# A DLRM tower in one core: NOT layers and the pairs' first layer as 2x2 block products from seven block products

### Which function is being tuned?

```python
# B = 512 rows, 8 fields, H = 1024; e[b, f] = tbl_f[ids[b, f]]
# not_idx = [2, 3]; and_pairs = [[0, 1], [2, 3]]; or_pairs = [[4, 5]]   (inputs of the kernel)
x_not = jnp.take(field_vectors, not_idx, axis=1)
t = jnp.tanh(jax.nn.relu(x_not @ Wn1 + bn1) @ Wn2 + bn2)
iv = field_vectors.at[:, not_idx, :].set(t)

def pair_fuse(pairs, W1, b1, W2, b2):
    v = jnp.concatenate([jnp.take(iv, pairs[:, 0], axis=1), jnp.take(iv, pairs[:, 1], axis=1)], axis=-1)
    return jax.nn.relu(v @ W1 + b1) @ W2 + b2
and_out = pair_fuse(and_pairs, Wa1, ba1, Wa2, ba2)
or_out = pair_fuse(or_pairs, Wo1, bo1, Wo2, bo2)
...
sum_res = and_out.sum(axis=1) + or_out.sum(axis=1) + jnp.einsum('bfh,f->bh', iv, remaining)
z = sum_res / count
h = jnp.maximum(jnp.concatenate([z, dense_ctx], axis=1) @ W_top1 + b_top1, 0.0)
h = jnp.maximum(h @ W_top2 + b_top2, 0.0)
y = h @ W_top3
```

### What does the change do?

Each of NOT1, NOT2 and the pairs' first layer (whose two halves become one layer of K = 2048) is taken as a 2x2 block product: the weight is split in two along K and in two along the output features, the batch in two halves of 256 rows; the moving operand of 512 columns holds 256 rows of two fields (or pairs). Seven block products with sums of weight blocks and of operand blocks take the place of eight (the form with U2 and U3 as shared partial sums). The operands are prepared in units of four tiles (128x2048). A slot is one weight chunk (24 matmuls); there are 93 slots, made from 109 loads of raw chunks, with five raw buffers and three pairs of high and low parts. VectorE makes the weight sums, the operand sums T1 to T4, the low parts, and two kinds of additions on results; ScalarE makes the high parts, copies partial sums and applies the functions. The NOT results go to DRAM, a block of 2x128 rows at a time, and are gathered from there into the pair and OR elements. The reading of rows for the rest sum now lies behind the pair layer, and the first tiles go by field pairs. OR, the second layers and the top have the same matmuls as before.

The diff, cut to its core (the new file's lines; blank ones left out):

```diff
-NOT1, NOT2, AND_A, AND_B, OR, SUM, TOPA, TOPB, CHUNKS = 0, 8, 16, 24, 32, 48, 64, 68, 69
+P1, P2, P3, P4, P5, P6, P7 = range(1, 8)
+NOT1, NOT2, AND = range(3)
+HALVES = (1, 1, 2)
+BANKS_X = (4, 0, 4)
+BANKS_Y = (0, 4, 0)
+B11, B12, B21, B22 = C11, C12, C21, C22 = range(4)
+UNITS_IN = 3
+W_SLOTS = 3
+RAW = 5
+def schedule():
+    slots, chunks = [], []
+    def load(*several):
+        chunks.extend(several)
+        return tuple(range(len(chunks) - len(several), len(chunks)))
+    unit = 0
+    for stage, base in ((NOT1, W_NOT1), (NOT2, W_NOT2), (AND, W_AND)):
+        halves = HALVES[stage]
+        def block(row, col, h, c):
+            return base + (2 * row + c) * 2 * halves + col * halves + h
+        for kinds in ((P1,), (P2,), (P6, P5), (P7,), (P4,), (P3,)):
+            for h in range(halves):
+                for c in range(2):
+                    for n, kind in enumerate(kinds):
+                        a11, a12, a21, a22 = (block(row, col, h, c) for row in range(2) for col in range(2))
+                        loads = {P1: (a11,), P2: (a12,), P6: (a22, a11, a21), P5: (), P7: (a21, a11), P4: (a22,),
+                                 P3: (a12,)}[kind]
+                        slots.append(Slot(stage, kind, h, c, unit + n, load(*loads)))
+                unit += len(kinds)
+    first_or = len(slots)
+    for u in range(4):
+        for c in range(4):
+            slots.append(Slot(None, None, u, c, unit + u, load(W_OR + 4 * c + u)))
+    for n in range(W_SUM, CHUNKS):
+        slots.append(Slot(None, None, 0, 0, None, load(n)))
+    begins, ends = {}, {}
+    for q, s in enumerate(slots):
+        begins.setdefault(s.unit, q)
+        ends[s.unit] = q
+    return slots, chunks, begins, ends, first_or
...
+NAMES = {1: ("B11", "B21", "T2", "T1", "T3", "T4", "B22"),
+         2: ("B11", "B11", "B21", "B21", "T2", "T1", "T2", "T1", "T3", "T3", "T4", "T4", "B22", "B22")}
...
+            for n, chunk in enumerate(LOADS):
+                if n == W_SLOTS:
+                    for bt in range(BT):
+                        sp.wait_ge(not_in[bt], 32)
+                if n >= RAW:
+                    by, count = FREED[n - RAW]
+                    sp.wait_ge(s_done if by == "s" else w_ready, count)
+                sp.dma_start(w_raw[:, n % RAW, :], weights[chunk]).then_inc(w_in[n % RAW], 16)
...
+            def gather_not(p, n, done):
+                mu, half = n // 2, n % 2
+                pool.wait_ge(turned, BT * p + 2 * half + 2)
+                pool.wait_ge(nt_out[n], 16)
+                nc.gpsimd.indirect_dma_start(
+                    out=element(p, half)[:, 4 * mu:4 * mu + 4, :].rearrange("p k b -> p (k b)"), out_offset=None,
+                    in_=nt_rows[n], in_offset=bass.IndirectOffsetOnAxis(ap=nt_index[:, p:p + 1], axis=0),
+                    bounds_check=2 * P - 1, oob_is_err=False).then_inc(done, 16)
...
+            def weight_hi(q):
+                if SLOTS[q].kind in (P6, P5, P7, P3):
+                    act.wait_ge(s_done, s_count(q))
+                else:
+                    loaded(act, SLOTS[q].loads[-1])
+                if q >= W_SLOTS:
+                    act.wait_ge(w_begun, q - 1)
+                nc.scalar.activation(w_hi[:, q % W_SLOTS, :], weight_source(q), ACT.Copy).then_inc(w_hi_done, 1)
+            def unit_hi(j):
+                source_made(act, j)
+                if j >= UNITS_IN:
+                    act.wait_ge(summed, 2 * UNIT_ENDS[j - UNITS_IN] + 2)
+                nc.scalar.activation(part_of(j, 0), unit_source(j), ACT.Copy).then_inc(x_hi, 1)
+            def seed(stage, m):
+                act.wait_ge(summed, when(stage, P1, m))
+                act.wait_ge(block_out[C12], MT * (stage - 1) + m + 1)
+                nc.scalar.activation(bank_y(stage, m), bank_x(stage, m), ACT.Copy).then_inc(seeded, 1)
+            def copy_u2(stage, m):
+                act.wait_ge(summed, when(stage, P6, m))
+                nc.scalar.activation(u2[:, m, :], bank_y(stage, m), ACT.Copy).then_inc(u2_out, 1)
+            def copy_u3(stage, m):
+                act.wait_ge(summed, when(stage, P7, m))
+                nc.scalar.activation(u3[:, m, :], bank_y(stage, m), ACT.Copy).then_inc(u3_out, 1)
+            def finish(stage, n, m):
+                if n == C11:
+                    act.wait_ge(summed, when(stage, P2, m))
+                elif n == C21:
+                    act.wait_ge(summed, when(stage, P4, m))
+                else:
+                    act.wait_ge(c22_added if n == C22 else c12_added, MT * stage + m + 1)
+                src = u3[:, m, :] if n == C22 else bank_y(stage, m) if n == C21 else bank_x(stage, m)
+                src = halves(src)
+                dst = (tile_of(hid, n, m) if stage == NOT1 else nt_out_tile[n % 2][:, :, m, :]
+                       if stage == NOT2 else src)
+                col = (C_BN1, C_BN2, C_BA1)[stage] + MT * (n // 2) + m
+                bias = par[:, col:col + 1]
+                if stage == AND and n != C22:
+                    if n == C11:
+                        act.wait_ge(nt_out[C21], 16)
+                    else:
+                        act.wait_ge(t_done, t_count(AND, "T4", 1))
+                    nc.scalar.activation(and_block(n)[:, m * HB:(m + 1) * HB], src[:, 1, :], ACT.Relu, bias=bias)
+                    src = dst = src[:, 0, :]
+                nc.scalar.activation(dst, src, ACT.Tanh if stage == NOT2 else ACT.Relu, bias=bias
+                                     ).then_inc(block_out[n], 1)
+            def store_not(n):
+                act.wait_ge(block_out[n], MT * (NOT2 + 1))
+                act.dma_start(nt_rows[n].rearrange("(f p) w -> p f w", f=2),
+                              nt_out_tile[n % 2][:].rearrange("p f k b -> p f (k b)")
+                              ).then_inc(nt_out[n], 16)
...
+            def weight_sums(q):
+                s = SLOTS[q]
+                kept = keep[:, 2 * s.half + s.c, :]
+                first, *others = (w_raw[:, n % RAW, :] for n in s.loads)
+                for n in s.loads:
+                    loaded(dve, n)
+                if s.kind == P6:
+                    a22, (a11, a21) = first, others
+                    nc.vector.tensor_tensor(a21, a21, a22, ALU.add).then_inc(s_done, 1)
+                    dve.wait_ge(s_done, s_count(q) - 1)
+                    if s.stage == AND and s.half == 1:
+                        dve.wait_ge(nt_out[C12], 16)
+                    nc.vector.tensor_tensor(kept, a21, a11, ALU.subtract).then_inc(s_done, 1)
+                elif s.kind == P7:
+                    a21, (a11,) = first, others
+                    nc.vector.tensor_tensor(a11, a11, a21, ALU.subtract).then_inc(s_done, 1)
+                else:
+                    nc.vector.tensor_tensor(kept, first, kept, ALU.subtract).then_inc(s_done, 1)
+            def weight_lo(q):
+                dve.wait_ge(w_hi_done, q + 1)
+                nc.vector.tensor_tensor(w_lo[:, q % W_SLOTS, :], weight_source(q), w_hi[:, q % W_SLOTS, :].bitcast(F32),
+                                        ALU.subtract).then_inc(w_ready, 1)
+            def unit_lo(j):
+                dve.wait_ge(x_hi, j - 1)
+                nc.vector.tensor_tensor(part_of(j, 1), unit_source(j), part_of(j, 0).bitcast(F32), ALU.subtract
+                                        ).then_inc(x_ready, 1)
+            def t1(stage, h):
+                block_made(dve, stage, B11, h)
+                block_made(dve, stage, B12, h)
+                b11 = block(stage, B11, h)
+                nc.vector.tensor_tensor(b11, block(stage, B12, h), b11, ALU.subtract).then_inc(t_done, 1)
+            def t2_(stage, h):
+                block_made(dve, stage, B22, h)
+                dve.wait_ge(t_done, t_count(stage, "T1", h))
+                nc.vector.tensor_tensor(halves(t2[:]), block(stage, B22, h), block(stage, B11, h), ALU.subtract
+                                        ).then_inc(t_done, 1)
+            def t4(stage, h):
+                block_made(dve, stage, B21, h)
+                dve.wait_ge(t_done, t_count(stage, "T2", h))
+                b21 = block(stage, B21, h)
+                nc.vector.tensor_tensor(b21, b21, halves(t2[:]), ALU.subtract).then_inc(t_done, 1)
+            def t3(stage, h):
+                b12 = block(stage, B12, h)
+                nc.vector.tensor_tensor(b12, block(stage, B22, h), b12, ALU.subtract).then_inc(t_done, 1)
+            def add_c22(stage, m):
+                dve.wait_ge(summed, when(stage, P5, m))
+                dve.wait_ge(u3_out, MT * stage + m + 1)
+                nc.vector.tensor_tensor(u3[:, m, :], bank_x(stage, m), u3[:, m, :], ALU.add).then_inc(c22_added, 1)
+            def add_c12(stage, m):
+                dve.wait_ge(summed, when(stage, P3, m))
+                dve.wait_ge(u2_out, MT * stage + m + 1)
+                nc.vector.tensor_tensor(bank_x(stage, m), bank_x(stage, m), u2[:, m, :], ALU.add).then_inc(c12_added, 1)
+            def pair_sum(n, i):
```

(288 more changed lines are left out.)

1018 lines of the change are left out of this document (541 added, 477 removed).

### What did one profiled run look like?

One profiled execution on the slowest core, in us unless ns is written; L12 is line 12 of the kernel. 1 busy time (PEld: TensorE's weight loads), 2 busy tenths in 40 slices (PEclk: granted clock), 3 DMA queues, 4 the chain that ended last, 5 costly groups with the idle time before them and its releaser, 6 DMA issues.

```text
span 584.6 us, 6309 instructions
## 1 busy us (share of the span) xinstructions
PE 570.6 (98%) x2540; PEld 473.0 (81%) x2540; DVE 269.8 (46%) x308; ACT 175.1 (30%) x226; POOL 158.8 (27%) x158
## 2 busy tenths in 40 slices
PE   5999999999999999999999999899999999999997
PEld 5888888888888888888888888688888888888885
DVE  7532222322333231302763467878677534764521
ACT  2443223213234312113613223623323421122133
POOL 4660000073174037272027144003343600000000
PEclk8899999999999999999999999989999999999998
DMA  6841211211242121242224211133368763223210
GB/s 200 297 124 37 70 39 36 67 43 37 77 122 90 41 69 36 81 131 82 67 64 135 91 36 38 35 108 109 91 193 268 205 158 108 97 84 109 100 43 1
DMA packets 21724, 55.82 MB, mean 95 GB/s; under 512 B 8032, under 2 KB 8160, under 8 KB 21696
## 3 DMA queue, kind: packets, MB, share of 16 engines
q1 hardware_dynamic: 10224, 36.29, 18.7%
q0 software_dynamic: 11136, 18.91, 11.3%
q10 hardware_dynamic: 336, 0.23, 0.2%
HBM read 70.06 MB, written 0.00 MB: 120 GB/s over the span
## 4 chain that ended last, share of the span: by engine, by line
PE 92%; DVE 3%; issue 1%; ACT 1%; DMA 1%; ACTq 0%; POOL 0%; DVEq 0%; POOLq 0%
PE gemm L753 30%; PE gemm L755 30%; PE gemm L754 30%; DMA rows<-tables,not_index 1%; DVE rest_rows L633 1%; DVE x L560 1%; PE gemm L809 1%; DVE w_lo L533 0%; PE gemm L798 0%; DMA head_i<-head 0%; ACT x L338 0%; ACT w_hi L314 0%; DVE gemm L611 0%; PE gemm L901 0%; DVE x L567 0%
## 5 line engine op out<-in xcount | busy, mean ns | idle before, releaser
L753 PE MATMUL gemm<-x,w_hi 128*128 128x512 f32 x552 | 215.9, 391 | 3.3 <-DVE w_lo L533 2.8
L755 PE MATMUL gemm<-x,w_lo 128*128 128x512 f32 x552 | 215.5, 390 | 0.0
L754 PE MATMUL gemm<-x,w_hi 128*128 128x512 f32 x552 | 215.4, 390 | 0.0
L533 DVE TENSOR_TENSOR w_lo<-w_raw,w_hi 128x1024 fp32r<-128x1024 f32 x69 | 84.4, 1225 | 192.3 <-ACT w_hi L314 191.9
L270 POOL DMA_INDIRECT rows<-tables,pair_index x96 | 104.7, 1090 | 201.4 <-DVE sources L550 172.8
L753 PEld LDWEIGHTS gemm<-x,w_hi 128*128 128x128 f32 x552 | 104.0, 188 | 25.7 <-DVE w_lo L533 3.2
L754 PEld LDWEIGHTS gemm<-x,w_hi 128*128 128x128 f32 x552 | 104.0, 188 | 21.6
L755 PEld LDWEIGHTS gemm<-x,w_lo 128*128 128x128 f32 x552 | 103.9, 188 | 21.6
L314 ACT ACTIVATE w_hi<-w_raw 128x1024 fp32r<-128x1024 f32 x69 | 72.9, 1057 | 143.6 <-PE gemm L753 135.2
L753 PE MATMUL gemm<-hid,w_hi 128*128 128x512 f32 x256 | 99.6, 389 | 0.0
L754 PE MATMUL gemm<-hid,w_hi 128*128 128x512 f32 x256 | 99.6, 389 | 0.0
(11 more groups left out here) (83 smaller groups left out, 225.5 us busy)
## 6 DMA issues: line engine op xcount, KB each, us to landing
w_raw<-weights SPq DMA_DIRECT2D x69, 512.0 KB, 3.3
rows<-rest_rows POOLq DMA_DIRECT2D x16, 128.0 KB, 5.8
rows<-tables,pair_index POOLq DMA_INDIRECT x96, 2.8
rows<-tables,rest_index POOLq DMA_INDIRECT x32, 2.4
head_i<-head SPq DMA_DIRECT2D x1, 103.5 KB, 2.1
sources<-dense_t ACTq DMA_DIRECT2D x3, 32.0 KB, 1.9
sources<-w_dense ACTq DMA_DIRECT2D x3, 32.0 KB, 2.1
rows<-tables,not_index POOLq DMA_INDIRECT x4, 5.2
```

The costliest lines, as they stand in the source:

```text
L533: nc.vector.tensor_tensor(w_lo[:, c % 2, :], w_raw[:, c % 2, :], w_hi[:, c % 2, :].bitcast(F32), ALU.subtract).then_inc(w_ready, 1)
L753: first = nc.tensor.matmul(bank(g), wh, moving[:, 0, k, :], start=start, stop=False)
L754: nc.tensor.matmul(bank(g), wh, moving[:, 1, k, :], start=False, stop=False)
L755: return first, nc.tensor.matmul(bank(g), wl, moving[:, 0, k, :], start=False, stop=stop)
```

### What were the times without the change?

| | |
|---|---|
| time, median of 3 runs | 586.74 us (586.45 to 587.25) |
| the profiled execution | 586.56 us, span of its trace 584.6 us |
| mean granted clock of TensorE | 0.989 |
| TensorE matmul busy | 570.6 us (98%), 2540 matmuls |
| VectorE busy | 269.8 us (46%) |
| ScalarE busy | 175.1 us (30%) |
| GpSimd busy | 158.8 us (27%) |
| HBM read | 70.06 MB |
| TensorE's share of the chain that ended last | 92% |

### Did it help?

Run time went down by 1.7%.

The changed kernel takes 576.41 us (574.91 to 576.55), the kernel before 586.6 us; the ratio is 0.9827 (95% interval 0.9804 to 0.9851, clear of 1). It is faster by 10.2 us, where the seven products in place of eight take 43 us of matmuls away.

The account below looks back on a forecast made before the run. TensorE was taken as the limit where the change acts, with VectorE's added work fitting. 586.7 - 43.3 (fewer matmuls) + 0.9 (matmuls that open banks) + 5 (waits) = 549, stated as 548 us, range 541 to 562.

Parts of the forecast that it names:

- What is saved: NOT1, NOT2 and the pairs' first layer: 192 fewer matmuls, all on the path, at 0.2256 us each, 43.3 us.
- VectorE's work: Added work fits: 66 of 75.8 us in a NOT layer, 128 of 151.6 in pairs, 75 of 86.6 in OR.
- The rival in which VectorE's volume makes the change slower: VectorE at 1.3 times its estimated work in the three layers and OR: about 592 us; slower had chance 0.05.
- The allowance for waits: Over the changed layers, some waits of in-order VectorE and ScalarE reach TensorE: 5 us allowed.
- the store and gather of the NOT results: NOT results going to DRAM and back: two or more slots of slack, slots of 5.4 us.
- The places: Waits reach TensorE while first tiles become T2, at layer changes, and where three additions a slot meet gathers; 5 us together.

### Why the change gave 10 us and not 39

The prediction was 548 us, 541 to 562, and the kernel took 576.4 where the kernel before took 586.6. The direction was right, the size was not, and one term of the sum is to blame: 5 us for waits, which cost 33.

**What is saved: right.** The prediction took away 192 matmuls at 0.2256 us, 43.3 us. With the row gathers of the pair and OR elements left out and all else kept, the kernel took 543.4 us, against 586.4 before: 43.0 us.

**VectorE's work: right.** The prediction had 66 of 75.8 us (87%) in a NOT layer, 128 of 151.6 in the pairs' first layer and 75 of 86.6 in OR, and held that it fits. In the run without row gathers, where TensorE hardly waits (layer bounds estimated from its matmuls), VectorE was busy 63.8, 121.1 and 69.7 us in the second NOT layer, the pair layer and OR. In the changed kernel, from 120 to 180 us, inside the second NOT layer, it was busy 81% and TensorE all of the time. VectorE's total of 395.6 us is the same in both. Cutting its 24 turns to a quarter each brought 4.2 us only (572.2 us). The rival in which VectorE's volume makes the change slower did not come.

**The allowance for waits: the step that failed.** It was 5 us for waits that come through to TensorE; they cost 33.0 us (576.4 - 543.4). The prediction saw that VectorE works in order, but expected the waits from ScalarE's copies, at the layer changes and where additions meet gathers, and gave no price to a turn whose rows are late. The main cause is that the turn of gathered rows (VectorE's transpose of a unit of 128x1024 for the pair and OR layers) was counted as 1.2 us of work and not as a gate; VectorE stood 39.7 us at these turns. The kernel before has four row buffers, its gathers run far ahead, and its turns never stood idle for rows. The changed kernel has two. A unit of rows is four gathers, which GpSimd issues at least 1.3 us apart, and the last landed 3.7 us after its start where the trace shows it: with a buffer free, the four that began at 304.75 us had landed at 313.7, 8.9 us later. Turns that follow each other sooner wait, and VectorE works in order, so the low parts of weights behind them are late and TensorE has no weights to go on with. GpSimd for its part waited 138.3 us for turns that free a buffer, so its rate over the span was not the limit; the waits of VectorE stand where turns follow each other closely. Spreading the turns was not tried. The Trainium skill (Perfetto Trace Analysis, section "Tensor Engine Instruction (MATMUL, LD_WEIGHTS)") calls ACT, DVE and GPSIMD "strict FIFO". The trace agrees: VectorE waited 6.21 us at a turn while additions and a low part stood behind it.

With VectorE's wait at the turns taken away, the gathers still being issued, the kernel took 558.3 us: 18.1 of the 33.0 us. With a third row buffer and nothing left out it took 560.2 us, 16.2 us less.

**That the store and gather of the NOT results have two or more slots (10.8 us) of slack: wrong, by the queue.** The way by DRAM is not too long: without row gathers no stall of over 0.6 us is left in the layers. Nor is there that much slack: the block that stalled TensorE had then landed at 182.9 us, and ScalarE took it at 186.0, 3.1 us later. But its gathers are issued by GpSimd behind row gathers that in turn wait for turns. A block whose store was issued at 176.9 us was gathered at 202.0 us, and TensorE stood 11.5 us for it. With the turns' wait gone, and the two gathers of that block put ahead of the last eight row gathers, this wait fell from 12.0 to 4.9 us (551.6 us in place of 558.3).

**The places.** The prediction named the first tiles, the layer changes, and the additions of rest rows. The stalls came around the two layer changes (4.4 us idle from 95 to 120 us, 13.1 from 180 to 220) and inside the pair layer (8.0 from 300 to 360), a place that it had not named. While the first tiles become operands, from 40 to 60 us, TensorE was idle 0.9 us, and behind 360 us, with the rest additions, 3.0 of 213 us.

**The clock.** Of the 32.3 us lost in these three stretches, 25.5 are idle time and 6.8 for the most part matmuls at half clock. After each of the waits of 4.4, 11.5 and 6.8 us the matmuls start 0.43 us apart (a granted clock of 0.50, 1.2 GHz) before they return to 0.226 (1.00, 2.4 GHz); after the first this lasts from 113.3 to 119.2 us. After the wait of 1.4 us at 183.0 it does not come. The Trainium skill (TensorE: Matmul & The Clock Gate, section "What's actually happening") has 1.2 GHz as the state of an idle array and 2.4 GHz as the busy one; the granted clock shows both levels here, 0.50 from 113 to 119 us and 1.00 from 120 to 180. The prediction had no term for it.

**Slips in the prediction's numbers.** They don't change the outcome. The 5.0 us given as TensorE's longest wait before are the total of two, the longest 4.3. VectorE's busy time before, 19 to 32 us, is that of stretches of 75 and 90 us, so 19 to 27 in 75.8. The sum gives 549 and 548 was said. The rival's 592 us does not come from its own terms either: 46 us more work on 544 or 549 us gives 590 or 595.

**What stays open.** The turns' wait and the order of the gathers account for 24.8 of the 33.0 us (576.4 - 551.6); 8.2 us are left to the run without row gathers. The longest wait left is 4.9 us, for the NOT block. The last gather for it landed 7.7 us after its issue there, and 4.0 us after it in the run where it was issued behind the row gathers; what slowed it was not tested. And moving the gate is not enough: with three buffers, the block's gathers ahead and the turns of the moved rows put later, the kernel took 557.7 us, only 2.5 us under three buffers alone, as VectorE then waited 4.4 us at a turn in front of the low part of a block that had been ready.

### What carries over to other kernels?

When a change fills the slack of an in-order engine, list not only the work it does but every point at which it waits for another queue, and compare the time to refill a buffer (here about 9 us) with the distance between two uses, the closest and not the mean; a buffer given up to make room is part of the change's price. Two streams of gathers in one engine's queue have one order, so a short transfer that the critical path needs inherits the waits of what stands ahead of it. The full gain is seen by taking the suspected stream out while keeping the work: here it showed all 43 us at once. It takes the stream's traffic out too, so a second run that keeps the traffic and removes only the wait belongs beside it.

### What did the runs show of the hardware?

An indirect gather held GpSimd for about 1.00 us where nothing slowed it, with 0.30 us to the next, both for 256 elements of a row in each of 128 partitions (L469) and for 1,024 elements of a NOT block (L479). So where nothing slowed it the number of instructions, not their bytes, set GpSimd's pace. Some took 2 to 3 us, for a reason that no run shows: the 96 row gathers took 125.0 us, 1.30 us each.

Long waits of TensorE cost more than their length: 6.8 us, most of it matmuls at half clock, came on top of 25.5 us idle in the three stretches, about a quarter more.
